# A graph convolution streams both halves of its operand at once, and three engines share taking it out

## The edit

The high and low parts of the operand lie side by side, so that one matmul streams 256 columns into 256 columns of bank 7: the high part's sums in its first 128, the low part's in the second. The result is (first + second) x dinv + bias, in three steps: ACT takes out second x dinv, POOL adds the bias to it, and DVE makes first x dinv + that. TensorE's wait for `biased` stays where it was.

```diff
+        zl = s.yz[:, 1, :].rearrange("p (a n) -> p a n", n=HID)
+        low_r, offset = sem("low"), sem("offset")
...
                             dve.wait_ge(lo_r, t - 2)
-                            dve.wait_ge(conv, t - 2)
+                            dve.wait_ge(offset, t - 2)
                             dve.scalar_tensor_tensor(z[:, 1 - odd], bank(s, CONV, BL, 0, HID), s.dinvN[:, bass.ds(t - 3, 1)],
-                                                     s.sb1[:, :], ALU.mult, ALU.add).then_inc(biased, 1)
+                                                     zl[:, 1 - odd], ALU.mult, ALU.add).then_inc(biased, 1)
...
+                    if scale:                                     # POOL, ahead of its split
+                        pool.wait_ge(low_r, t - 2)
+                        pool.tensor_tensor(zl[:, 1 - odd], zl[:, 1 - odd], s.sb1[:, :], ALU.add).then_inc(offset, 1)
...
+                    if scale:                                     # ACT, ahead of the copies of its turn
+                        hold(act, s.held, (conv, t - 2))
+                        act.activation(zl[:, 1 - odd], bank(s, CONV, BL, HID, HID), ACT.Copy,
+                                       scale=s.dinvN[:, bass.ds(t - 3, 1)]).then_inc(low_r, 1)
...
-                            act.wait_ge(biased, t - 1)
+                            hold(act, s.held, (biased, t - 1))
...
-                dst = bank(s, CONV, BL, 0, HID)
+                dst = bank(s, CONV, BL, 0, 2 * HID)
...
-                                for p in range(2):
-                                    pe.matmul(dst, s.adj[0:BL, bass.ds((t - 2) * N + h * BL, BL)],
-                                              s.h1[:, h, p * HID:(p + 1) * HID], start=(h == 0 and p == 0), stop=False,
-                                              skip_group_check=True)
+                                pe.matmul(dst, s.adj[0:BL, bass.ds((t - 2) * N + h * BL, BL)], s.h1[:, h, :],
+                                          start=(h == 0), stop=False, skip_group_check=True)
...
-                        for p in range(2):
-                            mm = pe.matmul(dst, s.ident16[0:BL, 0:BL], blk(s.h1[:, :, p * HID:(p + 1) * HID], t - 2),
-                                           start=False, stop=(p == 1), skip_group_check=True)
-                        mm.then_inc(conv, 1)
+                        pe.matmul(dst, s.ident16[0:BL, 0:BL], blk(s.h1, t - 2), start=False, stop=True,
+                                  skip_group_check=True).then_inc(conv, 1)
```

## The computation

```python
xn = layernorm(x)                                  # x: 3125 x 256
deg = segment_sum(1, dst);  norm = deg[src]**-.5 * deg[dst]**-.5   # 50000 edges and self loops
def gcn_conv(v, W, b):
    h = v @ W                                      # W1: 256 x 128, W2: 128 x 256
    return segment_sum(h[src] * norm[:, None], dst, 3125) + b
h = relu(gcn_conv(xn, W1, b1))                     # the change is in this one
g = gcn_conv(h, W2, b2)
x = x + g + linear_attention(xn)
x = x + sliced_attention(layernorm(x))
```

## Where the time went without the edit

| | |
|---|---|
| median of 3 runs | 559.07 us |
| the profiled execution's own time | 559.86 us |
| its span in the trace | 558.1 us |
| busy in the span: PE, DVE, ACT, POOL | 487.5, 360.8, 248.8, 241.5 us |
| busy from 200 to 210 us: PE, DVE, ACT, POOL | 10.00, 8.56, 7.98, 1.95 us |
| granted TensorE clock from 200 to 210 us | 1.00 |
| twelve one-hot matmuls begin, in two turns that follow one another | 200.06 and 205.10 us |
| `biased` made on VectorE (L984), first and last start | 143.6 and 263.9 us |

### Profiler output for the unedited kernel

How to read it: one execution, slowest core, us unless ns; L and a number is a source line. 1 busy time by engine, 2 the same in 40 slices (tenths; PEclk the granted TensorE clock), 3 DMA queues, 4 the chain that set the end, 5 groups by cost and what they waited for, 6 DMA issues and landing times. The chain is left out here.

```text
span 558.1 us, 12110 instructions
## 1 busy us (share of the span) xinstructions
PE 487.5 (87%) x4071; PEld 356.3 (64%) x4071; DVE 360.8 (65%) x715; ACT 248.8 (45%) x520; POOL 241.5 (43%) x311
## 2 busy tenths in 40 slices
PE   3579999878999999998599899999999786687896
PEld 1235676546999999997446455555556554345896
DVE  3454758758887888881015778788777999326332
ACT  2336554646877787784202343444443444401000
POOL 3678685650111111120003566666666777383000
PEclk9797999997999999999699899999999998865899
DMA  4622221100000000000011014110111100000132
GB/s 127 150 82 79 74 73 57 47 19 1 3 3 0 0 0 0 0 0 2 23 44 50 26 38 119 37 31 27 37 38 38 46 2 0 1 11 1 46 100 86
DMA packets 22221, 21.18 MB, mean 38 GB/s; under 512 B 3096, under 2 KB 21441, under 8 KB 22178
## 3 DMA queue, kind: packets, MB, share of 16 engines
q1 hardware_dynamic: 17968, 16.46, 10.5%
q10 hardware_dynamic: 3250, 3.20, 1.8%
q0 software_dynamic: 960, 0.96, 0.7%
HBM read 14.21 MB, written 6.40 MB: 37 GB/s over the span
## 5 line engine op out<-in xcount | busy, mean ns | idle before, releaser
L1024 ACT ACTIVATE adj<-PS 125x500 f32 (+3 forms) x175 | 90.7, 566 | 25.6 <-PE PS L1056 23.7
L1067 PE MATMUL PS<-h_parts,adj 125*125 125x128 f16 x1250 | 94.1, 223 | 1.3 <-DVE yz L984 1.2
L1067 PEld LDWEIGHTS PS<-h_parts,adj 125*125 (+1 forms) x1250 | 83.5, 137 | 2.8 <-issue 1.8
L1499 PE MATMUL PS<-adj,h_parts 125*128 125x500 f16 (+1 forms) x350 | 80.2, 353 | 0.0
L1000 POOL TENSOR_TENSOR h_parts<-yz,h_parts 125x128 f32 (+1 forms) x25 | 21.3, 854 | 120.4 <-ACT h_parts L1032 120.4
L1056 PE MATMUL PS<-agg_rows 128*125 128x125 f16 x625 | 60.0, 229 | 1.5 <-issue 1.4
L977 DVE TENSOR_TENSOR agg_rows<-iotaW,loT 128x750 f16<-128x750 f16 x100 | 57.4, 574 | 3.5 <-DVEq L73 2.9
L977 DVE TENSOR_TENSOR agg_rows<-iotaW,keyT 128x750 f16<-128x750 f16 x100 | 57.4, 574 | 0.0
L767 PE MATMUL PS<-adj 128*125 128x512 f32 x100 | 53.5, 661 | 0.0
L1499 PEld LDWEIGHTS PS<-adj,h_parts 125*128 125x128 f16 x350 | 32.5, 97 | 31.8 <-issue 0.5
L402 POOL TENSOR_TENSOR adj<-adj,minus_half 125x9 f32<-125x9 f32 (+2 forms) x28 | 46.8, 1670 | 11.6 <-DVE adj L497 8.7
(11 more groups left out here) (219 smaller groups left out, 849.1 us busy)
## 6 DMA issues: line engine op xcount, KB each, us to landing
adj<-in_x SPq DMA_DIRECT2D x50, 125.0 KB
xnT_spill<-adj SPq DMA_DIRECT2D x25, 125.0 KB, 2.2
out<-adj ACTq DMA_DIRECT2D x25, 125.0 KB
keyT<-xnT_spill SPq DMA_DIRECT2D x9, 125.0 KB, 2.1
loT<-xnT_spill SPq DMA_DIRECT2D x8, 125.0 KB, 2.0
adj<-xnT_spill SPq DMA_DIRECT2D x8, 125.0 KB, 2.1
adj<-in_wkvT SPq DMA_DIRECT2D x1, 512.0 KB, 4.9
adj<-in_WxT SPq DMA_DIRECT2D x1, 512.0 KB, 11.3
```

Of the source, the lines that this page charges most:

```text
L1024: act.activation(dst, src, ACT.Copy).then_inc(copied, 1)
L1067: pe.matmul(dst, s.adj[0:BL, bass.ds((t - 2) * N + h * BL, BL)], s.h1[:, h, p * HID:(p + 1) * HID], start=(h == 0 and p == 0), stop=False, ...
L1499: mm = pe.matmul(bank(s, CV[c % 2], 128, 0, n * BL), s.h2[:, h, p * HID:(p + 1) * HID], adj[:, c * CHUNK:c * CHUNK + n, h, :], start=(x == ...
```

## Measured

Slower: a run takes 4.6% more time than it did.

| | before | after |
|---|---|---|
| median | 559.57 us (4 runs, 558.39 to 560.22) | 583.56 us (4 runs, 583.38 to 589.59) |
| ratio, of all four runs each (the medians give 1.043) | | 1.0457, 95% interval 1.0388 to 1.0527 |
| the profiled execution, its span | 559.86, 558.1 us | 583.38, 581.6 us |
| busy in the span: PE, DVE, ACT, POOL | 487.5, 360.8, 248.8, 241.5 us | 484.7, 360.9, 257.8, 240.7 us |
| `biased` made on VectorE, first to last start | 143.59 to 263.87, 120.3 us | 144.20 to 286.59, 142.4 us |

The span grew by 23.5 us, and 22.1 us of it lie between the first and the last `biased`. The granted TensorE clock (the share of full speed that the chip lets TensorE run at) is 1.00 from 200 to 210 us in both. So the stage of the change is all that has to be explained.

A forecast was written before the change was run, and what follows sets the result against it. TensorE was taken to set the pace; standing still 1.55 us less 0.4 to 0.6 saved gives about 1.0 us a turn, 22 us over 22 turns, plus 3 at the end: 559 + 25 = 584 us, range 574 to 592.

The forecast's parts named there:

- TensorE sets the pace: In the convolution stage: 77 matmuls a turn without a gap, 5.04 us; VectorE waits 0.79 us a turn for TensorE.
- TensorE's wait, said to be 1.55 us: Between two convolutions: twelve one-hot matmuls hide 0.81 us of the emptying chain, so TensorE stands still about 1.55 us.
- The rival case: ACT and POOL with hand-overs take only 0.3 to 0.5 us, hidden behind twelve matmuls: 547 us; faster by over 0.3%: 5%.
- The saving of 0.4 to 0.6 us a turn: Convolution's matmuls on TensorE, halved from 52 to 26 with doubled columns: 3.4 us become 2.8 to 3.0 us.
- The price of the narrow matmul: TensorE matmuls of 125 or 128 columns, about 65 ns each; 52 of them in the convolution make 3.4 us.
- The wide one: A 256-column TensorE matmul with new weights, taken as 115 ns from 34.6/300.
- The chain of 2.35 to 2.45 us: Emptying the convolution's bank through ACT, POOL and VectorE, from one convolution's end back to TensorE, hand-overs included: 2.35 to 2.45 us.
- The failed step: POOL's add in the chain that empties the bank: about 0.97 us, as POOL's subtraction of the same shape.
- The three guessed hand-overs: In the emptying chain: 0.21 us to POOL, some 0.15 to VectorE, about 0.1 to TensorE; the last two called estimates.
- its turn of 5.04 us: Length of one turn before the change, in the convolution stage, holding 77 matmuls of about 65 ns each.
- 22 was said: Turns with one-hots: each grows by about 1.0 us, over 22 turns about 22 us.
- 3 together was said: Last turns, without one-hots to hide anything, and the final result through the longer chain: 3 us more.

## Review

### Why the size came out right although two of its terms were wrong

**The main cause.** The change made the kernel slower, 583.56 us against 559.57, because TensorE has only bank 7 for the convolution's sums and waits until it is empty. Emptying it went from one VectorE instruction to ACT, POOL and VectorE one after another. From the end of one convolution to the start of the next it is now 1.91 us, where it was 0.81, and the page shows 23.7 us in which the convolution's matmuls waited for VectorE's join (the instruction that adds the two halves and comes last), in a span that grew by 23.5. With VectorE taking out both halves alone the chain was 1.19 us and the kernel took 566.09 us; without POOL's addition it was 1.38 us and 570.31 us. In the changed kernel and in these two the turn is that chain plus 4.17 or 4.18 us.

**What bounds the stage, and which side the change falls on.** It was said that TensorE sets the pace, that 0.81 us between two convolutions are filled by twelve one-hot matmuls, and that a longer chain stops TensorE beyond that. This held: TensorE's wait, said to be 1.55 us, was 1.07 us in the turn from 203.76 to 205.67 us, and follows 1 to 1 what is in the chain. The rival case, that 0.3 to 0.5 us more in the chain would still hide behind the twelve matmuls, had no room: before the change the chain took all of the 0.81 us (0.21 to VectorE, 0.35 there, 0.25 to TensorE), and with VectorE taking out both halves, 0.38 us more, TensorE already stood still for 0.35 us.

**The saving of 0.4 to 0.6 us a turn from half as many, twice as wide matmuls was wrong.** The run with the chain kept and the matmuls narrow again took 584.02 us, with a mean turn of 6.16 us against 6.08: the saving is 0.08 us. The price of the narrow matmul was the error. Its 65 ns were the whole turn divided by its 77 matmuls, of which the one-hot ones are dearer: twelve took 0.85 us before the change, 71 ns each (205.10 to 205.95 us). 50 of the convolution's back to back took 2.91 us in the trace of before, 58 ns each. The wide one was about right, 110 ns where 115 was said. By its own prices the prediction would have saved 3.4 - 3.0 = 0.4 us; nothing in it gives the 0.6 at the upper end. A wide matmul takes nearly the time of two narrow ones (110 against 116 ns), so the time goes with the columns, and the change left their number as it was. By the Trainium skill ("TensorE: Matmul & The Clock Gate", back-to-back issue gap) an isolated warm matmul takes N/2.4 + 2.5 ns, 56 and 109 ns here, with which the trace agrees; the 81 ns that the same section measured for a stream of loads and 128-column matmuls is not what this trace shows, 58.

**The chain of 2.35 to 2.45 us was wrong as well; it is 1.91.** ACT's 0.38 (0.37) and VectorE's 0.35 were right. The failed step took POOL's add as 0.97 us, as its subtraction of the same shape. The add took 0.46. The three guessed hand-overs nearly cancel: ACT to POOL 0.08 us where 0.21 was said, POOL to VectorE 0.20 for 0.15, VectorE to TensorE 0.25 for 0.1. Before the change the subtraction took 0.98 us (at 203.87 us) beside a VectorE at its two-input one-hot instructions, and 0.43 us in the same trace in the last turns, where VectorE was idle (at 254.91, 257.48 and 261.28 us). In the changed kernel VectorE stands waiting for POOL, so POOL runs undisturbed, and its subtraction too fell to 0.43 us. With two one-hot instructions of VectorE moved beside POOL's work, in one run of 620.75 us, the subtraction took 0.87 us again and VectorE's own instructions 0.76 to 0.83 in place of 0.58. The Trainium skill ("SBUF — State Buffer", who interferes with whom) states that a VectorE instruction with two SBUF inputs contends with a GpSimd instruction that reads SBUF, and that the order of issue decides who waits; the runs agree: the add that started first kept its 0.46 us.

**Why 584 was still hit.** That was luck: the two errors have opposite signs and about one size. Predicted: 1.55 us of standing still less 0.5 us saved, 1.0 a turn. Measured: a gap longer by 1.91 - 0.81 = 1.10 less 0.08, 1.02 for the two turns compared, and 0.93 in the mean turn, 6.08 against 5.15. The difference is a cost that the prediction did not have: its turn of 5.04 us was a short one. In every fourth turn of the kernel before, TensorE's twelve matmuls begin late and the gap is 1.12 us instead of 0.81; in the changed kernel that delay disappears in the wait. Averaged over four turns the gap grew from 0.90 to 1.89 us, and 0.99 less 0.08 is 0.91. With the true chain and the predicted saving the turn would have grown by only 0.6 us, 13 us in 22 turns, and with the predicted chain and the true saving by 1.5 us, 33 us. The span's growth of 23.5 us is 19.8 in the turns with one-hots (22 was said), 2.3 in the last three turns and 0.8 behind them (3 together was said), and 0.6 ahead of the first `biased`.

### What to carry to other kernels

- Where one bank is both the target of the next sum and the source of the last one, count the path from the last matmul's end to the next one's start, hand-overs included. Sharing the work among three engines in series makes it longer; here 0.83 us of new work a turn (ACT 0.37, POOL 0.46) and its hand-overs cost 24 us in all, although neither engine was short of time.
- Take a matmul's price from an unbroken run of the same matmuls, and not from a turn divided by its count. Merging matmuls of 128 columns into ones of 256 saved 0.08 us a turn, 3% of a convolution, as the 256 columns took 110 ns where two times 128 had taken 116.
- Before a POOL duration is used for a new place, ask what VectorE did beside it and what it will do then.

### What the runs showed that was not expected

- With a longer stall the clock fell too. In the changed kernel, with a wait of 1.07 us a turn, the granted clock stayed at 1.00 from 140 to 280 us. With two of VectorE's one-hot instructions put between ACT's step and the join, TensorE waited 1.66 to 2.25 us a turn and the clock was 0.76 to 1.00 by stretches of 20 us; directly behind one such wait, from 194.70 to 197.60 us, it was 0.50, the 1.2 GHz level: five wide matmuls took 1.32 us, and 0.84 in a turn at 1.00. That the wait brought the fall is read from this one trace and was not tested apart. That kernel took 620.75 us where 595 was expected. Of the 26 us, about 14 are the clock (a mean turn of 7.79 us and not 7.14, over 21 turns) and about 11 a chain that grew by 1.07 us and not by 0.55.
- In the kernel before, POOL's subtraction took 1.09 us in one turn (at 249.96 us) and 0.43 in the next (at 254.91), with the same shapes; VectorE was at its one-hots beside the first and idle beside the second.

```profile
249.96 1.09 POOL L1000 TENSOR_TENSOR h_parts<-yz,h_parts 125x128 f16<-125x128 f32 x1 [3.97 <-ACT h_parts L1032]
...
254.91 0.43 POOL L1000 TENSOR_TENSOR h_parts<-yz,h_parts 125x128 f16<-125x128 f32 x1 [3.85 <-ACT h_parts L1032]
```

- The releaser named beside a wait can be wrong. In the kernel with VectorE alone, TensorE's 0.35 us before the convolution were put down to an ACT copy of the current turn, for which the program does not have it wait there; the end of VectorE's join plus the usual 0.25 us fits.
